# Gate weights in two loads, and other homes for the gated output, in a block on eight cores

**Trace summary.** How to read it: one execution, slowest core, us unless ns; L and a number is a source line. 1 busy time by engine, 2 the same in 40 slices (tenths; PEclk the granted TensorE clock), 3 DMA queues, 4 the chain that set the end, 5 groups by cost and what they waited for, 6 DMA issues and landing times.

```text
span 2053.3 us, 23702 instructions; the slowest of 8 cores (2025.9 to 2053.3 us)
## 1 busy us (share of the span) xinstructions
PE 1893.4 (92%) x8886; PEld 861.6 (42%) x8886; DVE 1051.7 (51%) x1212; ACT 770.7 (38%) x706; POOL 150.8 (7%) x263
## 2 busy tenths in 40 slices
PE   1689999999999999999999999998997999988998
PEld 0234444444444444444434444444443444433443
DVE  6756652455440130075555555655556285656554
ACT  4678764323331111144646555564651000011110
POOL 2001100000002231000000000000001000000000
PEclk9999999999999999999999999999998999999999
DMA  9566643445447987132323232323258994685763
GB/s 304 186 179 204 185 131 83 96 97 87 82 75 150 172 171 150 52 83 52 78 77 77 77 80 59 88 55 90 54 140 244 191 286 127 174 247 133 226 194 113
DMA packets 132913, 274.55 MB, mean 134 GB/s; under 512 B 68928, under 2 KB 73152, under 8 KB 117824
## 3 DMA queue, kind: packets, MB, share of 16 engines
q0 software_dynamic: 32016, 182.99, 37.8%
q1 hardware_dynamic: 100784, 90.04, 15.5%
HBM read 233.67 MB, written 98.57 MB: 162 GB/s over the span
## 4 chain that ended last, share of the span: by engine, by line
PE 74%; DMA 17%; DVE 3%; issue 2%; ACT 2%; POOL 0%; another core or an unknown queue 0%; DVEq 0%; SPq 0%; POOLq 0%; ACTq 0%
PE pp L762 27%; PE pp L825 20%; PE pp L699 9%; DMA wgt<-WG 9%; PE pp L650 8%; PE pp L838 7%; DMA xs<-s_x 3%; DMA wf<-WfT 2%; PE pp L776 2%; DMA xqqT<-xqq 1%; DMA s_x<-xs 1%; PE pp L719 1%; DVE gi L1411 0%; DMA x<-xN 0%; DVE xs L1499 0%
## 5 line engine op out<-in xcount | busy, mean ns | idle before, releaser
L762 PE MATMUL pp<-znT,wp 128*128 128x512 bf16 x2560 | 552.9, 379 | 0.0
L762 PEld LDWEIGHTS pp<-znT,wp 128*128 128x128 bf16 x2560 | 250.4, 98 | 301.6
L650 PE MATMUL pp<-wq,xqT 128*128 128x512 fp8e4 x1024 | 227.3, 383 | 3.5 <-ACT wq L986 2.9
L825 PE MATMUL pp<-u,wgt 128*128 128x512 bf16 x760 | 179.0, 393 | 42.8 <-DMA wgt<-WG 42.8
L825 PE MATMUL pp<-u,gs 128*128 128x512 bf16 x760 | 170.1, 379 | 2.1 <-DVE pp L1474 2.1
L825 PE MATMUL pp<-tu,gs 128*128 128x512 bf16 x760 | 170.2, 379 | 0.0
L1376 DVE SCALAR_TENSOR_TENSOR uacc<-rin,vecs,uacc 128x2048 f32<-128x2048 f32 x40 | 94.0, 2351 | 137.4 <-ACT uacc L1026 135.3
L838 PE MATMUL pp<-wo,gatB 128*128 128x512 bf16 x640 | 140.7, 383 | 15.2 <-DMA gatB<-s_g 15.2
L650 PEld LDWEIGHTS pp<-wq,xqT 128*128 128x128 bf16 x1024 | 100.3, 99 | 124.0 <-issue 9.3
L838 PE MATMUL pp<-wo,gatA 128*128 128x512 bf16 x640 | 138.9, 379 | 0.3 <-DVE xs L1499 0.3
L825 PEld LDWEIGHTS pp<-u,wgt 128*128 128x128 bf16 x760 | 75.2, 100 | 143.2 <-issue 62.5
(11 more groups left out here) (150 smaller groups left out, 2021.5 us busy)
## 6 DMA issues: line engine op xcount, KB each, us to landing
wgt<-WG POOLq DMA_DIRECT2D x20, 1280.0 KB, 10.2
wp<-WP POOLq DMA_DIRECT2D x40, 512.0 KB, 7.6
x<-xN POOLq DMA_DIRECT2D x16, 1024.0 KB, 6.7
wf<-WfT POOLq DMA_DIRECT2D x16, 1024.0 KB, 35.4
s_x<-x POOLq DMA_DIRECT2D x16, 1024.0 KB, 5.5
s_x<-vbo POOLq DMA_DIRECT2D x16, 1024.0 KB, 12.7
xs<-s_x SPq DMA_DIRECT2D x64, 256.0 KB, 6.8
s_x<-xs SPq DMA_DIRECT2D x64, 256.0 KB, 6.2
```

The source lines that it names most:

```text
L650: return pe.matmul(p[:, q * 512:(q + 1) * 512], M.xqT[0][j % len(M.xqT[0])][:, c * 128:(c + 1) * 128], M.wqh[h][c][:, q * 512:(q + 1) * 51 ...
L762: mm = pe.matmul(M.pr[n % 4][:, q * 512:(q + 1) * 512], M.wp[b % 4][:, i * 128:(i + 1) * 128], M.znT[:, o:o + 512], start=(i == 0), stop=( ...
L825: mm = pe.matmul(slot[:, k:k + 512], left[:, o + c * 128:o + (c + 1) * 128], right, start=(fresh and c == 0), stop=(c == 9), skip_group_ch ...
```

**Old kernel.**

| what | value |
|---|---|
| time, median of 3 (lowest, highest) | 2051.7 us (2047.3, 2052.02) |
| the profiled execution, its span | 2055.2 us, 2053.3 us on the slowest core |
| spans of the eight cores | 2025.9 to 2053.3 us |
| PE, DVE, ACT busy | 92%, 51%, 38% |
| gate stage, blocks 1 to 19, on PE | 909.4 to about 1540 us |
| granted clock, 910 to 1020, 1020 to 1150, 1150 to 1300, 1300 to 1500 us | 1.00, 0.96, 0.98, 0.99 |
| output projection begins; first wait of over 15 us in it | about 1540 us; between 1545 and 1592 us |
| one weight block, from request to landing | 10.2 us median, x20 |

**Task.**

```python
x = x + 0.5 * ffn(layernorm(x), W)            # ternary weights, 8-bit activations, 2048 x 2048
z = layernorm(x)
left = gelu(z @ Wl + bl)                      # 2048 -> 2560
u = causal_conv4(z @ Wr + br) + conv_b        # 2048 -> 2560
r = sigmoid(u @ Wa + ba); i = sigmoid(u @ Wi + bi)      # the gates, 2560 -> 2560
a = exp(-8 * softplus(-lam) * r)
h_t = a_t * h_(t-1) + sqrt(1 - a_t**2) * (i * u)_t      # scan over the tokens
x = x + (left * h) @ Wo + bo                  # 2560 -> 2048
x = x + 0.5 * ffn(layernorm(x), W)
```

**Change tried.** The block's weights are laid out anew (the halves of one gate are exchanged), so that the quarter that only P4 and the sums read lies at 0:1280. A block is loaded by two DMAs: columns 1280:5120 once P2 and the sums of the block that lies there are done, columns 0:1280 once its P4 is done. `gatB` and some neighbours get other homes in SBUF, and its chunks are requested one group at a time as their room is free, part of them ahead of the second half of the first output weights. The first residual tiles are requested sooner too.

```diff
-    hi = [174, 176, 178, 196, 198, 200, 202, 146]
+    hi = [174, 176, 178, 180, 182, 184, 186, 146]
-    M.u12 = [at("u12_%d" % i, 1024, BF16, 128 + 2 * i) for i in range(2)]
+    M.u12 = [at("u12_%d" % i, 1024, BF16, 124 + 2 * i) for i in range(2)]
-    M.ge = at("ge", 1024, F32, 124)
+    M.ge = at("ge", 1024, F32, 128)
-    M.xs = [at("xs%d" % i, 512, F32, kb) for i, kb in enumerate((188, 190, 192, 194, 60, 62, 142, 144))]
+    M.xs = [at("xs%d" % i, 512, F32, kb) for i, kb in enumerate((60, 62, 188, 190, 192, 194, 142, 144))]
-    y2 = at("yy", D, F32, 180)
+    y2 = at("yy", D, F32, 196)
...
-    sp.wait_ge(S.g_out, 2 * KH)
-    for n in range(NXS):
+    sp.wait_ge(S.gt_mm, gate_done(19, P3))
+    load_xs(0)
+    load_xs(1)
+    sp.wait_ge(S.g_out, 39)
+    load_xs(2)
+    load_xs(3)
+    sp.wait_ge(S.g_out, 40)
+    for n in range(4, NXS):
         load_xs(n)
...
+    def load_wy(b):
+        po.dma_start(out=M.wgt[b % 2][:, 1280:5120], in_=M.WG[b][:, 1280:5120]).then_inc(S.wg_in[b % 2], 16)
+
+    def load_wx(b):
+        po.dma_start(out=M.wgt[b % 2][:, 0:1280], in_=M.WG[b][:, 0:1280]).then_inc(S.wgx_in[b % 2], 16)
...
     for b in range(2, KH):
-        po.wait_ge(S.gt_mm, gate_done(b - 2, P4) if b > 2 else 4)
+        po.wait_ge(S.gt_mm, gate_done(b - 2, P2) if b > 2 else 4)
         if b > 2:
             po.wait_ge(S.g_sum, 4 * (b - 2))
-        po.dma_start(out=M.wgt[b % 2][:], in_=M.WG[b]).then_inc(S.wg_in[b % 2], 16)
+        load_wy(b)
+        if b > 2:
+            po.wait_ge(S.gt_mm, gate_done(b - 2, P4))
+        load_wx(b)
...
-    load_gat(0, 10, 19, S.ga_in[1])
+    load_gat(0, 10, 19, S.wo0_ga_in[1])
+
+    def load_gat_one(c):
+        po.dma_start(out=M.gat[1][c], in_=M.s_g[rows(c), half(1)]).then_inc(S.gb_in, 16)
+
+    po.wait_ge(S.gt_mm, gate_done(19, P7))
+    for c in (12, 13, 14):
+        load_gat_one(c)
+    load_gat(1, 10, 12, S.gb_in)
+    po.wait_ge(S.gt_mm, gate_done(19, P3))
+    load_gat_one(15)
+    load_gat_one(16)
     po.wait_ge(S.gt_mm, gate_done(19, P4))
-    po.dma_start(out=M.wo0[1][:], in_=M.WO[0][:, 5120:10240]).then_inc(S.wo0_in[1], 16)
+    po.dma_start(out=M.wo0[1][:], in_=M.WO[0][:, 5120:10240]).then_inc(S.wo0_ga_in[1], 16)
+    load_gat(1, 0, 10, S.gb_in)
+    po.wait_ge(S.g_ga, 39)
+    po.wait_ge(S.g_exp, 39)
     po.wait_ge(S.g_st[1], 16 * 13)
-    po.wait_ge(S.g_out, 2 * KH)
-    load_gat(1, 0, 12, S.gb_in)
-    for c in range(12, 19):
-        po.dma_start(out=M.gat[1][c], in_=M.s_g[rows(c), half(1)]).then_inc(S.gb_in, 16)
+    load_gat_one(17)
+    load_gat_one(18)
...
@@ gate_product: P1 waits for wg_in alone; P4 reads the quarter at 0
-        left, o = {P1: (raw, 2560), P2: (raw, 3840), P4: (raw, 1280), P5: (M.gs[0], 0),
+        left, o = {P1: (raw, 2560), P2: (raw, 3840), P4: (raw, 0), P5: (M.gs[0], 0),
...
@@ sum_w: the sums of block m
-        a21, a22 = raw[:, 0:1280], raw[:, 1280:2560]
+        a21, a22 = raw[:, 1280:2560], raw[:, 0:1280]
         if i == 0:
             v.wait_ge(S.wg_in[m % 2], 16 * (m // 2 + 1))
+            v.wait_ge(S.wgx_in[m % 2], 16 * (m // 2 + 1))
             v.tensor_tensor(gs[0][:], a21, a22, ALU.add).then_inc(S.g_sum, 1)
```

More of the change, by code:

```diff
@@ L308, in allocate @@
     S.wg_in = sems("wg_in", 2)
+    S.wgx_in = sems("wgx_in", 2)
     S.lf_in = sems("lf_in", 3)
@@ L326, in allocate @@
     S.g_st = sems("g_st", 3)
-    S.ga_in = sems("ga_in", 2)
+    S.wo0_ga_in = sems("wo0_ga_in", 2)
     S.gb_in = sem("gb_in")
@@ L333, in allocate @@
     S.g_out = sem("g_out")
-    S.wo0_in = sems("wo0_in", 2)
     S.wo_in = sems("wo_in", 4)
@@ L464, in load_u12 @@
             sp.wait_ge(S.u_st, 160)
-            sp.wait_ge(S.pr_mm, proj_done(36))
+            sp.wait_ge(S.pr_mm, 80)
         if b >= 3:
@@ L584, in gpsimd_program @@
             for g in (0, 1):
-                po.dma_start(out=M.wgt[g][:], in_=M.WG[g]).then_inc(S.wg_in[g], 16)
+                load_wy(g)
+                load_wx(g)
     for b in range(2, KH):
-        po.wait_ge(S.gt_mm, gate_done(b - 2, P4) if b > 2 else 4)
+        po.wait_ge(S.gt_mm, gate_done(b - 2, P2) if b > 2 else 4)
         if b > 2:
             po.wait_ge(S.g_sum, 4 * (b - 2))
-        po.dma_start(out=M.wgt[b % 2][:], in_=M.WG[b]).then_inc(S.wg_in[b % 2], 16)
+        load_wy(b)
+        if b > 2:
+            po.wait_ge(S.gt_mm, gate_done(b - 2, P4))
+        load_wx(b)
     def load_gat(kh, lo, hi, sem):
@@ L598, in gpsimd_program @@
     po.wait_ge(S.g_sum, 4 * 18)
-    po.dma_start(out=M.wo0[0][:], in_=M.WO[0][:, 0:5120]).then_inc(S.wo0_in[0], 16)
+    po.dma_start(out=M.wo0[0][:], in_=M.WO[0][:, 0:5120]).then_inc(S.wo0_ga_in[0], 16)
     for i in range(3):
         po.wait_ge(S.g_st[i], 16 * len(range(i, 36, 3)))
-    load_gat(0, 0, 10, S.ga_in[0])
+    load_gat(0, 0, 10, S.wo0_ga_in[0])
     po.wait_ge(S.gt_mm, gate_done(19, P6))
     po.wait_ge(S.g_st[0], 16 * 13)
-    load_gat(0, 10, 19, S.ga_in[1])
+    load_gat(0, 10, 19, S.wo0_ga_in[1])
[8 more added lines that the diff above has]
+    load_gat_one(16)
     po.wait_ge(S.gt_mm, gate_done(19, P4))
-    po.dma_start(out=M.wo0[1][:], in_=M.WO[0][:, 5120:10240]).then_inc(S.wo0_in[1], 16)
+    po.dma_start(out=M.wo0[1][:], in_=M.WO[0][:, 5120:10240]).then_inc(S.wo0_ga_in[1], 16)
+    load_gat(1, 0, 10, S.gb_in)
+    po.wait_ge(S.g_ga, 39)
+    po.wait_ge(S.g_exp, 39)
     po.wait_ge(S.g_st[1], 16 * 13)
-    po.wait_ge(S.g_out, 2 * KH)
-    load_gat(1, 0, 12, S.gb_in)
-    for c in range(12, 19):
-        po.dma_start(out=M.gat[1][c], in_=M.s_g[rows(c), half(1)]).then_inc(S.gb_in, 16)
+    load_gat_one(17)
+    load_gat_one(18)
     def load_wr(c):
@@ L770, in tensor_program @@
             pe.wait_ge(S.wg_in[0], 16)
+            pe.wait_ge(S.wgx_in[0], 16)
         pe.wait_ge(S.pr_ev, 77 + m)
@@ L774, in tensor_program @@
                 o = kh * 1024 + q * 512
-                k = w * 2560 + c * 128
+                k = 2560 + c * 128 if w else (c + 10) % KH * 128
                 mm = pe.matmul(M.pr[m][:, q * 512:(q + 1) * 512], M.wgt[0][:, k:k + 128],
@@ L842, in wo_mm @@
             mm.then_inc(S.wo_mm, 1)
-    pe.wait_ge(S.wo0_in[0], 16)
-    pe.wait_ge(S.ga_in[0], 16)
+    pe.wait_ge(S.wo0_ga_in[0], 32)
     for n in range(8):
@@ L854, in tensor_program @@
             wo_mm(n, c)
-    pe.wait_ge(S.wo0_in[1], 16)
-    pe.wait_ge(S.ga_in[1], 16)
+    pe.wait_ge(S.wo0_ga_in[1], 32)
     pe.wait_ge(S.g_out, 39)
@@ L861, in tensor_program @@
     pe.wait_ge(S.g_out, 40)
-    pe.wait_ge(S.gb_in, 128)
+    pe.wait_ge(S.gb_in, 144)
     for n in range(8, 64):
@@ L1582, in blocks, with turned_halves @@
         return w.reshape(nb, 128, kc * width)
+    def turned_halves(w):
+        return np.concatenate([w[:, :, 1280:], w[:, :, :1280]], axis=2)
     def cols(v):
@@ L1590 @@
                                                    blocks(L0_attn_Wl, KD, KH, 128)], axis=0)),
-        "WG": np.ascontiguousarray(np.concatenate([blocks(L0_attn_Wa, KH, KH, 128),
+        "WG": np.ascontiguousarray(np.concatenate([turned_halves(blocks(L0_attn_Wa, KH, KH, 128)),
                                                    blocks(L0_attn_Wi, KH, KH, 128)], axis=2)),
```

**After the run.** New time over old: 0.9756, so faster.

| | before | after |
|---|---|---|
| time, median (lowest of all; number of runs) | 2051.86 us (2047.3; 4) | 2001.74 us (1999.29; 4) |
| ratio, 95% interval | 1 | 0.9756, 0.9724 to 0.9788 |
| profiled execution, span of its slowest core | 2055.2, 2053.3 us | 2001.0, 1999.4 us |
| spans of the eight cores | 2025.9 to 2053.3 us | 1985.0 to 1999.4 us |

The kernel is 50 us faster.

A forecast was written before the change was run, and what follows sets the result against it. TensorE was taken to pace the gate stage, held up by waits for the weight block. From 2051.7 us, 41.3 (P1's waits), 6 (clock) and 10 (gated output) were taken off, giving 1994 us, range 1980 to 2012.

The forecast's parts named there:

- P1's wait goes: Gate stage: TensorE's 42.8 us over 17 waits for the weight block vanish, 1.5 us given back for leftovers; -41.3 us.
- the request of three quarters of the block six products earlier: Gate stage: requesting three quarters of the weight block 26 us earlier means P1 no longer waits for it.
- The ScalarE chain that P5 waits for leaves 0.6 us of room and does not take over: Gate round: P5 comes 2.4 us sooner, ScalarE's chain does not move; rounds close up to seven products of 4.35 us.
- The clock gives back 6 us: Gate stage: matmuls slowed by clock dips (224 ns at 0.96, against 218 at 0.99) should return about 6 us.
- dips follow the gaps: Gate stage: the granted clock falls after TensorE's waits, so removing them should return about 6 us.
- The gated output brings 10 us net: Output projection: the gated output's 15.2 us of waiting shrinks by earlier requests, counted as 10 us after losses.
- only a part of the gain would be lost again to waits for residual tiles and output weights: Output projection: with DMA engines 95% busy, part of the 15.2 us gain returns as other waits, leaving 10 us.

**Why the prediction was right in most and wrong in two steps.**

**The outcome and its main cause.** I predicted 1994 us, from 1980 to 2012; it was 2001.7. The kernel is 50 us faster because TensorE no longer stands ahead of P1 in the gate stage (of a block's seven products P1 is the first that reads its raw weights, and P4 the last): that wait was 42.8 us on the profiled core and is 0.0, and the stage fell from 630.7 to 576.5 us there, from 628.7 to 576.5 in the median of the cores. With the split load alone the gate stage took the same 576.5 us and the kernel 2008 to 2010 us; with the new homes and order of requests of the gated output alone the ratio was 0.9976, with an interval that reaches 1 (0.9947 to 1.0006).

**P1's wait goes, -41.3 us: right, with the weight on the smaller cause.** It went altogether. I had given the request of three quarters of the block six products earlier as the reason, and it was the smaller one. With both parts requested only after P4 the waits were still down to 6.6 us and the stage to 586.6 us, since P1 then waits for three quarters of a block, which land in 7.8 us, and it needs them 8.6 us after P4. The early request turned that near-tie into slack and brought the last 10 us of the stage; in the kernel's time only 3 us separate the two (2004.7 and 2001.7 us).

**The ScalarE chain that P5 waits for leaves 0.6 us of room and does not take over: right.** The trace after has its activation ending 0.4 us before P5 starts. That was the step on which a forecast of no gain would have hung, and reading two starts in one round settled it.

**The clock gives back 6 us: the step that dips follow the gaps was right, the term too small.** The gate stage on the profiled core gained 54.2 us, 11.4 more than its waits, and all of it is busy time. The matmuls on raw weights took 179.0 us and take 170.2, so 8.8 us are slow matmuls; the dips follow gaps, but not every gap. Behind five of the 17 waits, of 2.35 to 4.09 us, stood 46 matmuls of 413 to 631 ns in place of 379; behind the other twelve, one of them of 3.8 us, none. One such stretch and the one after it, windows of the kernel before: the length, TensorE's busy time and its matmuls in brackets come first, the granted clock is the third number from the end.

```profile
1028.90:1033.90 5.00, 5.00 (x12) 1.69 (x13) 2.91 (x4) 2.40 (x2) 0.00 (x0) 0.50 0.35 112
1034.20:1039.20 5.00, 5.00 (x24) 2.24 (x23) 0.00 (x0) 0.00 (x0) 0.00 (x0) 1.00 0.10 35
```

The granted clock was at its lower level, 1.2 GHz, in the first and at 2.4 GHz in the second. The other 2.6 us are about what 17 breaks in the overlap of matmuls come to: within a product they start 216 ns apart and last 379, so the last one before a wait runs 163 ns that no other covers, 2.8 us in all (an estimate). I had sized the term from whole stretches of the span, where a few slow matmuls are diluted. The page of before had the better row, the busy time of groups of equal count:

```profile
L825 PE MATMUL pp<-u,gs 128*128 128x512 bf16 x760 | 170.1, 379 | 2.1 <-DVE pp L1474 2.1
```

Against the 179.0 us of the group on raw weights it gives 8.9 us. The Trainium skill, TensorE: Matmul & The Clock Gate, Part 1, says that the default state is throttled and activity releases it; by that rule the clock should stay up in a stage without gaps, and the trace after agrees with 1.00 (one wait is left in it, of 2.1 us near its end).

**The gated output brings 10 us net: wrong.** The output projection took 294.1 us in the median after and 293.0 before; its waits were 13.9 us both times. The 15.2 us of waiting for `gatB`, the gated output of the second half of the tokens, went on the profiled core, and 11.1 us of waiting for output weights came in their place. The step that failed was that only a part of the gain would be lost again to waits for residual tiles and output weights, 5 us of 15, drawn from one core's DMA share of 95%: all of it was lost. I took the time of the transfers as given by this core's own engines. It is set by the other cores as well. On one core alone the changed kernel's output projection has no wait and takes 276.3 us, and the load that TensorE waits for there, the second half of the first output weights, lands in 13.3 us, against 22.8 to 29.9 us on eight cores.

By itself this part is worth 5 us (293.0 to 288.1 us). What I left out is what the gate stage's own gain does to the next stage: with the split load alone the untouched output projection grew from 293.0 to 300.7 us. The loads were requested at the same distance from the last product of the gate stage as before (17.1 us for the first of `gatB` on every core) and landed later, so it is not the core's own chain that came late. The spans of other executions bear it out: the median core's fell by 41 us with the split load alone (2041.0 to 2000.2 us, means over ten and two executions), where the gate stage, by the traces, fell by 52.

The likely reason is that the cores come into step. Before, the waits differed from core to core, and the gate stage ended between 1525.7 and 1553.3 us on the eight cores, each counted from its own start. Without waits every core's stage lasts 576.5 to 578.2 us, and with the split load alone it ended between 1484.5 and 1486.5. The cores' bursts of loads for the output projection then fall closer together. With the cores held back by 13.75 us one after another the stage takes 286.3 us in the median and waits 8.0. Requesting the output weights ahead of the `gatB` chunks mostly changed which load TensorE waited for and left the kernel's time where it was (ratio 0.9751).

That the waits of the changed kernel need neighbours is shown. That the loss with the short gate stage comes from arriving together is not: it is borne out by the staggered run in five cores of eight (282.6 to 286.6 us) and not in the other three (294.6 to 298.0 us), and that was one execution. Which cores disturb one another, and how far apart they have to be, stays open.

**The sum.** In the prediction stood -41.3, -6 and -10; between the slowest cores the traces have -42.8, -11.4 and -2.7, then +4.0 in the second feed-forward, where the wait for VectorE's first sums was 16.1 and became 21.1 us, and -1.0 ahead of the gates. The +4.0 is a matter of which core is slowest: the stage's median is 213.3 before and 212.5 after. Two misses of opposite sign partly cancelled, so that the total came within 8 us is in part luck.

**What to carry to other kernels.**

When an engine waits for a transfer, look first at how much of it that engine's next instruction needs: a load cut at the reader's border gave four fifths of the stage's gain here, the earlier request the rest. Price a short stand of TensorE with the slow matmuls behind it, from the busy time of the group that follows the wait against a group of the same count that does not: here 8.8 us on top of 42.8 of waiting. And if a stage with heavy transfers follows the one that gets shorter, do not take its length as given: read its waits with the neighbours in mind, as a full DMA share on one core looked alike whether the core was alone or not.

**What the runs showed of the hardware.**

- The start of the output projection moves 245 GB/s on one core of eight with a DMA share of 0.99, and 287 GB/s with 1.04 when the core is alone. The busy share was full both times and did not tell the two apart.
- The load of the second half of the first output weights, which casts to bf16 (1280 KB written), takes 27.6 us on core 2 of eight and 13.3 us alone. In the gate stage, where the changed kernel's DMA share is 0.34 to 0.42, neighbours cost nothing that TensorE sees: 576.5 us on eight cores and 576.6 on one.
- A wait of TensorE was followed by a stretch at half the clock in 5 of 17 cases (waits of 2.35 to 4.09 us) and not in 12 (waits of up to 3.8 us).
- The kernel's span is 1999.4 us on eight cores and 1950.7 on one: the 49 us lie in the work ahead of the gates (908.4 against 894.4 us), in the output projection (291.3 against 276.3) and in the second feed-forward (223.2 against 203.4), and none in the gate stage.
